# Key blocks spread over all turns with a ring of sixteen, x kept in memory, and GpSimd joining the edge keys

## The diff under test

The ring holds 16 key blocks, and in every turn of an image one k and one v block of the next image are projected, at steps 12 and 18. x is no longer held in SBUF during layer 0: SyncE loads each block from memory before it is normalised and again for the residual, and each finished block is stored to a buffer in memory, from which the constants stage of layer 1 loads all of it. The filling of "ones" and of the key stack's row moves to GpSimd's program of layer 0, and the first step waits for it. In the edge stage GpSimd joins slot and position (an add in the place of DVE's or, into the same buffer), DVE's maxima run one piece behind, the loop over pieces is unrolled, the loads wait for the parts of the piece before rather than its maxima, and the clears are half as large and twice as many.

```diff
-RING = 10
+RING = 16
...
+        self.x_landed = [sem(f"x_landed_{j}") for j in range(self.XN)]
+        self.res_landed = [sem(f"res_landed_{j}") for j in range(2)]
+        self.stored = [sem(f"stored_{j}") for j in range(2)]
+        self.filled = sem("filled")
...
-            if c == NCH - 2 and b + 1 < B:
-                for i in range(2):
-                    steps[10 + 8 * i].append(("k", (b + 1) * NCH + i))
-                    steps[12 + 8 * i].append(("v", (b + 1) * NCH + i))
-            if c == NCH - 1 and b + 1 < B:
-                for i in range(2, NCH):
-                    steps[8 * (i - 1) - 1].append(("k", (b + 1) * NCH + i))
-                    steps[8 * (i - 1) + 4].append(("v", (b + 1) * NCH + i))
+            if b + 1 < B:
+                steps[12].append(("k", g + NCH))
...
-        if u >= self.XN:
-            act.wait_ge(self.m_ready, self.xn_last(u - self.XN) + 1)
-        act.activation(self.t["xn"][:, u % self.XN, :], self.t["x_all"][:, block * CH:(block + 1) * CH], ACT.Identity,
+        act.wait_ge(self.x_landed[u % self.XN], (u // self.XN + 1) * 16)
+        act.activation(self.t["xn"][:, u % self.XN, :], self.t["xn"][:, u % self.XN, :], ACT.Identity,
                        scale=self.t["gn_a"][:, b:b + 1], bias=self.t["gn_b"][:, b:b + 1]).then_inc(self.xn_ready, 1)
...
+                if step == 0:
+                    pe.wait_ge(self.filled, 2)
...
-                x_now = t["x_all"][:, block * CH:(block + 1) * CH]
+                dve.wait_ge(self.res_landed[block % 2], (block // 2 + 1) * 16)
+                x_now = t["res"][:, block % 2, :]
                 dve.scalar_tensor_tensor(x_now, bank, t["proj_b"][:, 0:1], x_now, ALU.add, ALU.add) \
                    .then_inc(self.m_taken, 1)
...
+        def load_x(u):
+            sp.dma_start(t["xn"][:, u % self.XN, :], columns(self.x, self.xn_uses[u][1])) \
+              .then_inc(self.x_landed[u % self.XN], 16)
+
+        def load_residual(g):
+            j = g % 2
+            if g >= 2:
+                sp.wait_ge(self.stored[j], g // 2 * 16)
+            sp.dma_start(t["res"][:, j, :], columns(self.x, g)).then_inc(self.res_landed[j], 16)
+
+        def store(g):
+            sp.wait_ge(self.m_taken, self.index["proj", g] + 1)
+            sp.dma_start(columns(self.mid, g), t["res"][:, g % 2, :]).then_inc(self.stored[g % 2], 16)
+
+        if start:
+            for u in range(self.XN):
+                load_x(u)
+            load_residual(0)
+            self.next_x = self.XN
...
+        for turn in ([-1] if start else []) + list(turns) + ([self.TURNS] if end else []):
             for row in self.plan[turn + 1]:
                 for n, what in row:
+                    if self.next_x < len(self.xn_uses) and n == self.xn_last(self.next_x - self.XN):
+                        sp.wait_ge(self.m_ready, n + 1)
+                        load_x(self.next_x)
+                        self.next_x += 1
                     if what[0] in "kq":
                         spread(self.use(*what))
                         self.spread_so_far = self.use(*what) + 1
                     if what[0] == "row":
                         shift_row(what[1])
+                    if what[0] == "proj":
+                        store(what[1])
+                        if what[1] + 1 < self.TURNS:
+                            load_residual(what[1] + 1)
         for j in range(self.STAGES):
             sp.wait_ge(self.landed[j], (self.spread_so_far + self.STAGES - 1 - j) // self.STAGES * self.SPREAD)
+        if end:
+            for j in range(2):
+                sp.wait_ge(self.stored[j], self.TURNS // 2 * 16)
...
+                pool.memset(self.t["ones"][:, :], 1.0).then_inc(self.filled, 1)
+                pool.wait_ge(self.filled, 1)
+                pool.memset(self.t["ks"][96:97, :, :, :], MROW).then_inc(self.filled, 1)
+                pool.wait_ge(self.filled, 2)
...
-    w0, w1 = sb("edge_w0", [128, PIECE], I32), sb("edge_w1", [128, PIECE], I32)
-    key = sb("edge_key", [128, PIECE])
+    w0, w1 = sb("edge_w0", [128, 2, PIECE], I32), sb("edge_w1", [128, 2, PIECE], I32)
+    parts, keyed = sem("edge_parts"), sem("edge_keyed")
...
-    CLEARS = 32
+    CLEARS = 64
...
-                sp.wait_ge(taken, q * 2 + (j - 1 + LEAD))
+                sp.wait_ge(parts, q * 2 + (j - 1 + LEAD))
...
+        for p in range(PIECES):
+            pool.wait_ge(parts, p + (1 + LEAD))
+            pool.tensor_tensor(w0[:, p % 2, :], w0[:, p % 2, :], w1[:, p % 2, :], ALU.add).then_inc(keyed, 1)
...
-        with dve.Fori(0, PIECES // 2) as q:
-            for j in range(2):
-                own.at(q * (2 * OWN_PIECE) + (start + j * OWN_PIECE))
-                dve.wait_ge(loaded[j], q * 32 + 32)
+        for p in range(PIECES + 1):
+            j = p % 2
+            if p < PIECES:
+                dve.wait_ge(loaded[j], p // 2 * 32 + 32)
                 rows, cols = rc[:, j, 0, :], rc[:, j, 1, :]
-                own.inc(dve.tensor_tensor(w0[:, :], rows, cols, ALU.bitwise_xor))
+                own.inc(dve.tensor_tensor(w0[:, j, :], rows, cols, ALU.bitwise_xor))
                 own.sync()
 
-                own.inc(dve.scalar_tensor_tensor(w1[:, :], rows, ~(N - 1), w0[:, :], ALU.bitwise_and, ALU.bitwise_or))
-                own.inc(dve.scalar_tensor_tensor(w0[:, :], rows, 5, w0[:, :], ALU.logical_shift_left, ALU.bitwise_or))
+                own.inc(dve.scalar_tensor_tensor(w1[:, j, :], rows, ~(N - 1), w0[:, j, :], ALU.bitwise_and, ALU.bitwise_or))
+                own.inc(dve.scalar_tensor_tensor(w0[:, j, :], rows, 5, w0[:, j, :], ALU.logical_shift_left, ALU.bitwise_or))
                 own.sync()
 
-                own.inc(dve.scalar_tensor_tensor(w1[:, :], w1[:, :], float(BS), base[:, j, :], ALU.is_lt, ALU.mult))
-                own.sync()
-                own.inc(dve.tensor_tensor(key[:, :].bitcast(I32), w0[:, :], w1[:, :], ALU.bitwise_or))
-                own.sync_apart(gate[:, 0:1])
+                dve.scalar_tensor_tensor(w1[:, j, :], w1[:, j, :], float(BS), base[:, j, :], ALU.is_lt, ALU.mult) \
+                   .then_inc(parts, 1)
+            if p > 0:
+                key = w0[:, 1 - j, :].bitcast(F32)
+                if p > 1:
+                    dve.wait_ge(taken, p - 1 + LEAD)
+                dve.wait_ge(keyed, p)
                 for r in range(PIECE // RUN):
                     last = dve.max(top[:, r * 8:(r + 1) * 8], key[:, r * RUN:(r + 1) * RUN])
                 own.inc(last)
                 own.sync()
-                dve.scalar_tensor_tensor(
-                    k1[:, bass.ds(q * (2 * PIECE // RUN * 8) + j * (PIECE // RUN * 8), PIECE // RUN * 8)],
-                    top[:, :], PLACED, top[:, :], ALU.is_ge, ALU.mult).then_inc(taken, 1)
-                assert own.n == OWN_PIECE
+                at = (p - 1) * (PIECE // RUN * 8)
+                dve.scalar_tensor_tensor(k1[:, at:at + PIECE // RUN * 8], top[:, :], PLACED, top[:, :], ALU.is_ge, ALU.mult) \
+                   .then_inc(taken, 1)
...
+        for b in range(B):
+            sp.dma_start(t["x_all"][:, b * N:(b + 1) * N], mid[b]).then_inc(x_loaded, 16)
         sp.wait_ge(loaded, (4 + 1 + 2 + HEADS + 2 + 1 + QT + 2) * 16)
+        sp.wait_ge(x_loaded, B * 16)
...
+        mid = nc.dram_tensor("mid", (B, C, N), F32).ap()
+        t.update({
+            "wqk": sb("w_qk", [128, 2 * C]), "wv": sb("w_v", [128, C]),
+            "qk_b": sb("qk_bias", [128, 2]), "vbias": sb("vbias", [128, C]),
+            "proj_w": sb("proj_w", [128, C]), "proj_b": sb("proj_bias", [128, 1]),
+        })
+        with ExitStack() as c0:
+            t["x_all"] = sb("x_first", [128, B * N], F32, c0)
+            with ExitStack() as c:
+                edge_lists(nc, c, t, a, table)
+            with ExitStack() as c:
+                constants_and_norm(nc, c, t, a)
```

More of the change, by code:

```diff
@@ L101, with __init__ @@
     SPREAD = 3 * HEADS * 16
-    def __init__(self, nc, ctx, t):
+    def __init__(self, nc, ctx, t, x, mid):
         def sem(name):
             return ctx.enter_context(nc.semaphore("a0_" + name))
-        self.nc, self.t = nc, t
+        self.nc, self.t, self.x, self.mid = nc, t, x, mid
         self.xn_ready = sem("xn_ready")
@@ L149, in plan_all @@
                 steps[36].append(("q", g + 2))
-            if c == NCH - 2 and b + 1 < B:
-                for i in range(2):
-                    steps[10 + 8 * i].append(("k", (b + 1) * NCH + i))
-                    steps[12 + 8 * i].append(("v", (b + 1) * NCH + i))
-            if c == NCH - 1 and b + 1 < B:
-                for i in range(2, NCH):
-                    steps[8 * (i - 1) - 1].append(("k", (b + 1) * NCH + i))
-                    steps[8 * (i - 1) + 4].append(("v", (b + 1) * NCH + i))
+            if b + 1 < B:
+                steps[12].append(("k", g + NCH))
+                steps[18].append(("v", g + NCH))
             self.number(steps)
@@ L462, in shift_row, with columns @@
```

(64 more changed lines are left out.)

## The computation

```python
# layer 0, x: (4, 128, 64, 64)
x_norm = _group_norm(x, norm_w, norm_b)
q, k, v = (to_heads(t) for t in jnp.split(qkv_w @ x_norm + qkv_b, 3, axis=1))   # 4 heads of 32
attn = jax.nn.softmax(jnp.einsum('bhid,bhjd->bhij', q, k) * scale, axis=-1)     # 4096 x 4096
x = x + proj_w @ jnp.einsum('bhij,bhjd->bhid', attn, v) + proj_b
# layer 1: attention inside blocks of 32 tokens; mask and bias come from a list of 4194304 edges,
# of which the last one that falls on a (row, column) of a block counts
in_blk = (rows // 32 == cols // 32) & (rows // 32 < num_blocks)
attn_mask = attn_mask.at[b_safe, rl, cl].set(1.0)
edge_feats = edge_feats.at[b_safe, rl, cl].set(ef_flat)
t = t + _L1_attn_ref(_ln_t(t), ...)
t = t + _L1_ffn_ref(_ln_t(t), ...)         # router over 8 experts, the best 2 count
```

## Baseline

| | |
|---|---|
| time, median of 3 runs | 5506.76 us (5503.5 to 5517.53) |
| the profiled execution | 5522.73 us, its span 5520.8 us |
| TensorE (PE), DVE, ScalarE (ACT), GpSimd (POOL) busy | 4700.3, 4361.1, 2486.3, 1820.5 us |
| PE idle before M matmuls until the spread of a key block landed | 90.0 us, 18 times, the longest 6.5 us |
| DVE's largest group, maxima of M | 2704.9 us, 4096 times |
| clears of the table | 32 issues of 2048 KB |
| loads of edges | 32 issues of 1024 KB, 12.0 us to landing |
| GpSimd's filling of a row of the key stack | 17.16 us, in the constants stage |

### One profiled run, no edit

How to read it: one execution, slowest core, us unless ns; L and a number is a source line. 1 busy time by engine, 2 the same in 40 slices (tenths; PEclk the granted TensorE clock), 3 DMA queues, 4 the chain that set the end, 5 groups by cost and what they waited for, 6 DMA issues and landing times. The chain is left out here.

```text
span 5520.8 us, 142181 instructions
## 1 busy us (share of the span) xinstructions
PE 4700.3 (85%) x59202; PEld 2111.7 (38%) x59202; DVE 4361.1 (79%) x8855; ACT 2486.3 (45%) x2723; POOL 1820.5 (33%) x2236
## 2 busy tenths in 40 slices
PE   0005999999889999987999999799999969998887
PEld 0001444444333333332444444344444426664433
DVE  8997778777678888886877777577777628877998
ACT  0000455555445555553555555355555645551111
POOL 0005666666501111111666666666660000000000
PEclk9997899999999999998999999999999988888999
DMA  9911000000012222221000000000000000000000
GB/s 360 387 43 29 8 5 5 5 8 11 17 55 75 75 75 75 77 71 52 5 5 8 5 5 14 19 5 5 5 10 6 2 15 1 0 1 12 15 17 17
DMA packets 139309, 221.73 MB, mean 40 GB/s; under 512 B 82984, under 2 KB 109360, under 8 KB 130096
## 3 DMA queue, kind: packets, MB, share of 16 engines
q0 software_dynamic: 73872, 68.61, 5.0%
q1 hardware_dynamic: 59024, 78.09, 4.5%
q10 hardware_dynamic: 5904, 67.44, 2.9%
HBM read 111.79 MB, written 76.87 MB: 34 GB/s over the span
## 5 line engine op out<-in xcount | busy, mean ns | idle before, releaser
L373 DVE TENSOR_REDUCE mx<-M 128x1 f32<-128x512 f32 x4096 | 2704.9, 687 | 760.7 <-PE M L86 736.3
L246 ACT ACTIVATE probs<-S 128x1024 f32<-128x1024 f32 x2048 | 2097.8, 1024 | 1799.2 <-PE S L86 1784.4
L86 PE MATMUL M<-k_stack,q_stack 96*32 96x512 f16 x16384 | 1768.6, 390 | 147.1 <-DMA k_stack<-stage 90.0
L86 PE MATMUL S<-q_stack,k_stack 97*32 97x512 f16 x16384 | 1321.4, 381 | 8.2 <-PEq L1616 6.9
L317 PE MATMUL O<-probs,ones 128*32 128x512 f32 x8192 | 1108.0, 600 | 0.0
L306 PE MATMUL O<-probs,v 128*32 128x512 f32 x8192 | 1100.6, 598 | 0.6 <-ACT o_sums L234 0.3
L965 POOL DMA_INDIRECT gval<-in_edge_values,gidx x1024 | 971.6, 949 | 343.0 <-issue 343.0
L86 PEld LDWEIGHTS M<-k_stack,q_stack 96*32 96x32 f16 x16384 | 519.5, 95 | 1120.4 <-DVE mx L373 644.8
L86 PEld LDWEIGHTS S<-q_stack,k_stack 97*32 97x32 f16 x16384 | 524.0, 98 | 819.7 <-issue 577.8
L799 POOL DMA_INDIRECT slot_table<-ev,idx x640 | 624.6, 976 | 240.0 <-issue 240.0
L598 PE MATMUL M<-mv,gmat 128*128 128x8 f32 x2 | 0.6, 356 | 445.0 <-DVE mv L575 445.0
(11 more groups left out here) (181 smaller groups left out, 3237.9 us busy)
## 6 DMA issues: line engine op xcount, KB each, us to landing
slot_table<-edge_zero ACTq DMA_DIRECT2D x32, 2048.0 KB, 15.7
edge_rc<-in_edges SPq DMA_DIRECT2D x32, 1024.0 KB, 12.0
list<-slot_table POOLq DMA_DIRECT2D x128, 256.0 KB, 3.3
slots<-slot_table POOLq DMA_DIRECT2D x128, 256.0 KB, 3.3
gval<-in_edge_values,gidx POOLq DMA_INDIRECT x1024
k_stack<-stage SPq DMA_DIRECT2D x384, 32.0 KB
q_stack<-stage SPq DMA_DIRECT2D x384, 32.0 KB
slot_table<-ev,idx POOLq DMA_INDIRECT x640
```

What stands on the lines that cost most here:

```text
L86: last = pe.matmul(out[r:r + D, :], stationary[:, r:r + D], moving, **flags)
L246: act.activation(t["probs"][:, (g * self.STEPS + s) % PROBS, :], t["S"][:, s % 2, :], ACT.Exp, scale=SCALE) \
L373: dve.reduce_max(t["mx8"][:, block % 2, row, kc:kc + 1], bank, AX.X).then_inc(self.m_taken, 1)
```

## On the chip

New time over old: 0.9729, so faster.

The kernel takes 5357.65 us (median, 5345.3 to 5370.6) against 5505.13 us before (four runs; the table above has the median of three): a ratio of 0.9729, 95% interval 0.9696 to 0.9761. That is faster by 147.5 us. The forecast was 5408 us, with a range from 5370 to 5450: the direction was right, the gain a third too small.

A forecast was written before the change was run, and what follows sets the result against it. Layer 0 was taken as bound by TensorE, the edge stage by DVE: 5507 - 89 (layer 0) - 22 (edge stage) + 15 (x loads and store) = 5411, say 5408 us, range 5370 to 5450.

The forecast's parts named there:

- old block in the way: Layer 0, image changes: with one block a turn and no old block in the way, three changes give about 99 us.
- the waits for key blocks and the lower clock: Layer 0, image change: 33 us are waits for key blocks just spread and the clock of 0.94 and 0.93.
- the projections themselves only move: Layer 0: k and v projections are real work that only moves, 2.1 us a block, 17 us an image.
- the hiccups of DVE: Layer 0: a k and v amid the maxima may cost DVE hiccups in 24 turns, 10 us back, net 89.
- 50 us of progress: Layer 0, image change: 29.4 of 68.15 us of ScalarE's exponentials per window missing, taken as 50 us of progress.
- 22 us for the edge stage: Edge stage, bound by DVE: moving the or, 36.7 us over 16 pieces, to GpSimd saves 22 us.
- contention of DVE and GpSimd and for the last join: Edge stage: these take some of the or's 36.7 us, leaving 22 us saved.
- The clears ran on behind the edge stage: Edge stage: only the loads (a third) hold DVE up; the clears may finish during the group search behind.
- the first load of x: New on the path: the first x load, 4 us.
- The reload before layer 1 and the last store: Before layer 1: 8.4 MB from memory, 22 us at 383 GB/s against 16 us before; with last store, 11 us more.
- 383 GB/s as what DMA can give: Edge stage: DMA already 0.95 busy at 383 GB/s; list and table, 100.7 MB, need 263 us against DVE's 260.
- The rival: GpSimd's add holds DVE's port, loads queue behind clears, projections cost the gains: about 5530 us; slower by over 0.3%: 0.03.

## Looking back

### Why the prediction was right in direction and too small in size

**The main cause.** The kernel became 147.5 us faster, where 99 us had been forecast. In the traces layer 0 gained 129.5 us (forecast 89) and the edge stage 38.2 (forecast 22), and the new loads and stores of x cost 12 (forecast 15). Layer 0's gain is waiting that has gone, and with it the low clock. Before the change, TensorE waited at each of six key blocks in the last turn of an image, because each block was projected only four steps of 1.73 us before the maxima that need it, while it takes 11.8 us to bring it there (read from a kernel with the larger ring and the old places, which waited as long): projection, two operations of DVE, 7.7 us in which SyncE issues twelve copies one after another, 1.4 us of landing. Over three image changes that was 90.0 us of waits in 18 places, and in those turns the granted clock fell to 0.88 to 0.91. The change moves all k and v blocks far ahead and layer 0 shrinks from 3891.3 to 3761.8 us: 84.6 us less idle time of TensorE and 45.0 us less busy time for the same matmuls, the clock at 1.00.

**That it is the lead, neither the ring nor the spreading.** With the ring of sixteen but the old places of the projections, layer 0 took 3890.4 us, within 1 us of before, with 91.5 us of waits in 18 places. So the "old block in the way" that the forecast also named cost nothing that shows. With all eight blocks still in the last two turns of an image, but every key block at least 11 steps ahead, it took 3758.6 us, as in the changed kernel. With the old crowding of two and six blocks a turn and only the lead varied, the last turn of the first image took 175.7 us with 4 steps and 143.4 with 6, that of the second 183.7 with 4 and 145.2 with 8, that of the third 174.3 with 4 and 130.2 with 12. The larger ring is still needed, since it is what allows the blocks to come early (a ring of ten with early blocks can't be had, and wasn't tried).

**Right: the mechanism in layer 0.** The forecast named the waits for key blocks and the lower clock, and said that the projections themselves only move. It priced a k and v at 2.1 us and the hiccups of DVE at 0.4 us a turn, 61 us in all; measured are 1.9 us of work and 0.6 us of idle time, 2.5 us a turn, and 3.0 in the eight turns beside the table's maxima, 63 us in all. That the sum fits so well is in part luck: the 10 us of hiccups were a guess without a row.

**Wrong, the step that failed: "50 us of progress" lost at an image change, taken as the same three times.** The forecast compared ScalarE's busy time in two windows of 117 us at the third change with that of steady turns, found 29.4 us missing in the two together (it says per window, which is a slip; the 50 us go by the two together) and took the loss times three. Measured by turns it was 65.6, 73.4 and 63.9 us, 203 us in all, not 150. Three things made the term small. ScalarE's busy time isn't made of exponentials alone: the windows at the change held seven normalisations of x (5.6 us), two steady ones hold two (1.6 us), so progress looked better than it was; by exponentials alone it is 100.4 us, where the steady rate of 64 (65.5 us) in 115.4 us gives 132.9, or 57 us lost. The windows began at 3385 us, after the first two key blocks had been projected, so they left out the 5.4 us by which the last turn but one was longer. And the change that was read was the cheapest: the other two coincide with the end of a launched part, and the second runs beside the table's maxima as well. Of the 203 us, 10 are still there after the change (at the ends of the first two parts), and 63 come back as the work of 24 turns; 203 - 10 - 63 = 130, where the forecast had 89.

**Wrong, the second term: 22 us for the edge stage.** It was 38.2 us in the traces, and with the old edge stage put back alone the kernel took 5395.7 us against 5357.7. The operation taken off DVE (the or that joins slot and position) was 36.7 us, and the forecast took 15 us off for contention of DVE and GpSimd and for the last join. Measured, they cost 9 us, and pauses of DVE that the forecast hadn't counted gave 8 us back; some 2 us of the 38 are in neither. The cost is small because of where the add falls: 4.5 us on GpSimd, nearly all beside the maxima of 4.15 us. The cost was 0.32 us a piece, where the last 256-column operation waits for the add to end (746 ns instead of 425), 5 us in all, and one xor of 6.13 us at the second piece, when no maxima ran yet. Against it DVE's idle time between the first xor and the last maxima fell from 10.2 to 2.3 us: the waits before an xor, nearly all for loads, from 5.6 to 0.6, the pause before the 256-column operation from 2.3 to 0.6, the rest at operations and handovers that are gone. How much of this is the unrolled loop, the earlier issue of the loads or the smaller clears wasn't separated. A piece takes 13.92 us now, 16.58 us on average before (the forecast had read 16.15 from the first one). That contention is real and was escaped by order shows when a second add is put behind each so that it meets the xor: from the third piece on every xor then took 5.68 us instead of 2.28, and the kernel 5410.5 us in one execution.

The Trainium skill, "SBUF — State Buffer", section "Who interferes with whom", says that a DVE instruction with two SBUF inputs contends with a GpSimd instruction that reads SBUF, that one with at most one input, outside the 2-port modes, doesn't, and that the order of issue decides who is blocked. This case's traces agree: 5.68 us for the xor that came behind an add, 0.76 us for the short operation of two operands, 4.15 us for the maxima of one; and the one add that came behind a waiting xor took 5.64 us instead of 3.78. The Trainium skill, "GPSIMD Engine Reference", section "3.1 Elementwise — side-by-side cycle accounting", gives 4497 ns for a GpSimd add of 2048 fp32 columns; measured here, on int32, are 4502 ns.

**Right: the memory traffic.** The clears didn't hold the loads up: a load of edges landed in 9.9 us instead of 12.0. The clears ran on behind the edge stage, as forecast: the last were issued at 248 us, 10 us after the last maxima. The ramp of layer 0, with the first load of x in it, became 2.7 us longer (forecast 4). The reload before layer 1 and the last store cost 9.3 us (forecast 11): the 8.4 MB came at some 430 GB/s, median 19.1 us to landing, in part beside the 16 us of DVE's constants.

**Wrong, but without harm: 383 GB/s as what DMA can give.** The forecast set the 263 us that list and table need at this rate beside DVE's 260 us, as if DMA had nothing in reserve. The rate was what the edge stage asked for: 6.3 MB a piece in 16.58 us are 379 GB/s. With a piece every 13.92 us 422 moved, and with one every 17.32 us (the second add) 360, for 363 asked. The two times were equal because the one follows from the other.

**The rival**, a slower kernel through a blocked port, queued loads and projections that cost too much, about 5530 us, didn't come to pass; its first part is a real effect that this order avoids.

### What to carry to other kernels

When a buffer is filled by a chain (matmul, vector operations, a dozen DMA issues of one queue, landing), measure the chain from its first instruction to its first use, and put the first instruction so many steps ahead; a larger ring or an even spread only helps in so far as it allows this, and eight steps (13.8 us) were enough here for a chain of 11.8 us. Count also what else the queue issues in between: with six steps of lead one key block stood behind eight us of copies for a q block and TensorE waited 5.8 us for it. Price such a stall from the starts of a marker instruction that occurs equally often in each turn, over whole turns and at every place where it happens, and count both the idle time and the slower clock that goes with it. Before a transfer rate is taken for a limit, divide the bytes that one piece of work asks for by the time of a piece. An operation moved to GpSimd is nearly free beside one-operand work of DVE and held DVE's two-operand operation for 3.4 us where it met one: choose what stands next to it.

### What the runs showed of the hardware

- The granted clock followed the waits closely. With 30.4 us of waits in six places of a turn it was 0.88, with 8.6 us in three places 0.96, with none for key blocks 0.99 to 1.00, for the same matmuls. In the last turn of the third image the low clock cost 13 us beside 34 us of idle time. A level below 1 is a mean of stretches at 2.4 and at 1.2 GHz: in the last turn of the first image, before, the trace has six stretches of 6.8 us at half the full clock, and 0.88 is their mean with the rest of 175.3 us.
- The edge stage's DMA ran at 422 GB/s in the window from 140 to 210 us, with clears of 1024 KB in rows of 8 KB; before it was 383 GB/s, and 382 GB/s with the old edge stage put back. With the same small clears but a slower pace of the pieces (the second add) it was 360. So the pace sets the rate up to 383 at least. Whether 422 is the most that this mix allows, and whether the smaller clears matter, wasn't tested; in that window the DMA share was 1.01, and the pieces would have asked for 452.
- GpSimd's add of 128 x 2048 took 4.50 us with two different buffers and 3.78 us with one buffer as both operands. In all of the latter records but the first (5.64 us) the last 0.3 us of a two-operand operation of DVE overlap it, so alone it may be shorter.
- Two-operand operations of DVE and adds of GpSimd took turns: an xor that came 0.24 us after an add ended 2.14 us after the add's end (alone it takes 2.28 us), and an add that came behind a waiting xor took 5.64 us.
